# Attention and mixture of experts on one core: which engine makes the hidden halves of the first experts, and when the gate's exponential runs

### Which function is being tuned?

```
x = x + attention(q = layernorm(x) @ Wq.T, k = v = ctx @ Wq.T, causal)   # softmax(q k / sqrt(128)) v
f = layernorm(x)
gates = softmax(f @ gate_W);  cw = the two largest of 8, divided by their sum, else 0
for e in range(8):
    h   = relu(f @ W1[e] + b1[e])            # 128 -> 256
    f_out += cw[:, e] * (h @ W2[e] + b2[e])  # 256 -> 128;  f_out starts as f
x = x + f_out
```

### What was edited?

Gate's exponential moves from slot 29 to slot 30 on ScalarE, which is behind the evictions of the next group's first expert. The first experts of groups 1 to 3 leave FULL and are split; both of their subtractions are GpSimd's, and ScalarE evicts both tiles twice. One list served both "both subtractions on GpSimd" and "VectorE makes the float32 relu of the first tile"; it is now two. Expert 2 of group 1 and expert 1 of group 2 leave both lists: ScalarE makes all four evictions, and GpSimd and VectorE take one subtraction each.

```diff
-    FULL = ((0, 3), (0,), (0,), (0, 7))
-    TWO_ON_POOL = ((2,), (2, 3), (1, 3, 7), ())
+    FULL = ((0, 3), (), (), (7,))
+    TWO_ON_POOL = ((2,), (0, 3), (0, 3, 7), (0,))
+    RELU_ON_DVE = ((2,), (3,), (3, 7), ())
...
+    def relu_on_dve(g, e):
+        return e in RELU_ON_DVE[g]
+
     def relus(g, e):
-        return up_to(two_on_pool, g, e)
+        return up_to(relu_on_dve, g, e)
...
-        X_OUT, KEYS_OUT, VALUES_OUT, EXPS, PROBS_OUT, X_HI, GATE_EXP = 11, 13, 15, 16, 18, 26, 29
+        X_OUT, KEYS_OUT, VALUES_OUT, EXPS, PROBS_OUT, X_HI, GATE_EXP = 11, 13, 15, 16, 18, 26, 30
...
-                    if c == 0 and two_on_pool(g, e):
+                    if c == 0 and relu_on_dve(g, e):
                         nc.scalar.activation(h_hi[:, C * (e % 2), :], psH[0][:, :], ACT.Relu, bias=bias,
...
-                    if two_on_pool(g, e):
+                    if relu_on_dve(g, e):
                         pool.wait_ge(h0_ready, relus(g, e))
...
-                if two_on_pool(g, e):
+                if relu_on_dve(g, e):
                     dve.wait_ge(h_ready, (g * E + e) * C + 1)
...
-                elif is_split(g, e):
+                elif is_split(g, e) and not two_on_pool(g, e):
                     i = C * (e % 2) + 1
```

### What did one profiled run look like?

The page is one execution under the profiler, slowest core; times in us unless marked ns, Lnnn a source line. Parts: engine busy times, 40 slices in busy tenths (PEclk is TensorE's granted clock), DMA queues, the critical chain, the costliest instruction groups (busy, mean ns, idle before and its releaser), DMA issues. The chain is left out here.

```text
span 126.8 us, 3324 instructions
## 1 busy us (share of the span) xinstructions
PE 119.6 (94%) x1191; PEld 89.5 (71%) x1191; DVE 104.5 (82%) x404; ACT 93.1 (73%) x191; POOL 59.1 (47%) x62
## 2 busy tenths in 40 slices
PE   6987899999999999999999999799999999999991
PEld 2584686679768668779669778588676777776690
DVE  0619999897999999996999999748999999566682
ACT  4348477997779927995799847894999287989830
POOL 7199454335165950329357540456248613445300
PEclk9999999999999999999999999999999999999999
DMA  2999920000000000200000002000000002000002
GB/s 80 310 293 308 301 64 8 0 0 0 5 0 0 0 8 0 83 5 0 0 0 5 0 0 78 13 0 0 3 5 3 5 0 83 3 5 0 0 0 83
DMA packets 9904, 5.54 MB, mean 44 GB/s; under 512 B 504, under 2 KB 9888, under 8 KB 9888
## 3 DMA queue, kind: packets, MB, share of 16 engines
q1 hardware_dynamic: 9744, 5.27, 14.9%
q10 hardware_dynamic: 144, 0.07, 0.2%
HBM read 4.28 MB, written 1.05 MB: 42 GB/s over the span
## 5 line engine op out<-in xcount | busy, mean ns | idle before, releaser
L728 POOL TENSOR_TENSOR h_lo<-h,h_hi 128x512 f16<-128x512 f32 x23 | 27.5, 1195 | 43.4 <-ACT h L603 26.2
L603 ACT ACTIVATE h<-psH,b1T 128x512 f32<-128x512 f32 x58 | 39.3, 686 | 0.2 <-PE psH L414 0.2
L602 ACT ACTIVATE h_hi<-psH,b1T 128x512 f16<-128x512 f32 x46 | 31.6, 687 | 10.0 <-PE psH L414 10.0
L915 DVE SCALAR_TENSOR_TENSOR acc<-psY,weight_y,acc 128x128 f32<-128x128 f32 x125 | 35.1, 342 | 1.6 <-PE psY L435 1.4
L410 PE MATMUL psH<-x_hi,w_hi 128*128 128x512 f16 x62 | 23.5, 379 | 1.1 <-DVE h L894 0.7
L435 PE MATMUL psY<-w_hi,h_hi 128*128 128x128 f16 x208 | 24.6, 219 | 0.0
L435 PE MATMUL psY<-w_lo,h_hi 128*128 128x128 f16 x208 | 24.6, 219 | 0.0
L414 PE MATMUL psH<-x_lo,w_hi 128*128 128x512 f16 x62 | 23.5, 379 | 0.0
L411 PE MATMUL psH<-x_hi,w_lo 128*128 128x512 f16 x62 | 23.5, 379 | 0.0
L899 DVE TENSOR_TENSOR h_lo<-h,h_hi 128x512 f16<-128x512 f32 x20 | 13.7, 687 | 7.1 <-ACT h L603 6.9
L435 PEld LDWEIGHTS psY<-w_hi,h_hi 128*128 128x128 f16 x208 | 16.6, 98 | 2.6
(11 more groups left out here) (191 smaller groups left out, 201.8 us busy)
## 6 DMA issues: line engine op xcount, KB each, us to landing
w_sb<-in_L_ffn_W_dram SPq DMA_DIRECT2D x8, 256.0 KB, 4.8
out_dram<-acc SPq DMA_DIRECT2D x3, 256.0 KB, 2.3
x_sb<-in_x_dram SPq DMA_DIRECT2D x2, 256.0 KB, 4.5
ctx_sb<-in_ctx_dram SPq DMA_DIRECT2D x2, 256.0 KB, 4.8
x_sb<-in_x_dram SPq DMA_DIRECT2D x1, 512.0 KB, 6.8
ctx_sb<-in_ctx_dram SPq DMA_DIRECT2D x1, 512.0 KB, 7.7
out_dram<-acc SPq DMA_DIRECT2D x2, 128.0 KB, 1.8
wq_sb<-in_L_xattn_Wq_dram ACTq DMA_DIRECT2D x1, 64.0 KB, 2.8
```

The source lines that it names most:

```text
L602: nc.scalar.activation(h_hi[:, C * (e % 2) + c, :], psH[c][:, :], ACT.Relu, bias=bias, scale=scale)
L603: nc.scalar.activation(h[:, C * (e % 2) + c, :], psH[c][:, :], ACT.Relu, bias=bias, scale=scale).then_inc(h_ready, 1)
L728: nc.gpsimd.tensor_tensor(h_lo[:, i, :], h[:, i, :], h_hi[:, i, :], ALU.subtract).then_inc(hlo0_ready, 1)
L915: last = nc.vector.scalar_tensor_tensor(out=o, in0=y, scalar=weight_y[:, g % 2, t, e:e + 1], in1=o, op0=ALU.mult, op1=ALU.add)
```

### How long did it take before?

| what | value |
|---|---|
| time, median of 2 runs | 129.84 us (128.73 and 130.94) |
| the profiled execution's own time | 128.54 us |
| its span | 126.8 us |
| TensorE multiplications busy | 119.6 us (94%) |
| VectorE busy | 104.5 us (82%) |
| ScalarE busy | 93.1 us (73%) |
| GpSimd busy | 59.1 us (47%) |
| eviction of a hidden tile on ScalarE (L603) | 686 ns, a new one every 0.57 us |
| subtraction for h_lo: GpSimd (L728), VectorE (L899) | 1195 ns, 687 ns |
| ScalarE idle before gate's exponential (L580) | 6.6 us in 4 times, longest 2.4 us |
| last attention exponential of group 2 (L569) | from 80.83 to 81.22 us |
| granted TensorE clock | full in every slice |

### What did the forecast say?

The prediction took TensorE to bound the part that changes. Gains of 0.1 us in group 1, 0.6 us in group 2 and 0.45 plus 0.15 us in group 3 sum to 1.3 us: 128.5 us, range 127.1 to 129.8 us.

### Faster or slower?

Change in run time: +0.6%.

| | before | changed |
|---|---|---|
| time, median | 129.25 us (33 runs, from 127.98) | 129.87 us (34 runs, from 128.43) |
| ratio | | 1.006, 95% interval 1.0034 to 1.0086 |
| profiled execution: time, span | 128.54, 126.8 us | 129.72, 127.9 us |
| TensorE begins the last expert's hidden product | 119.28 us | 118.79 us |
| last VectorE instruction begins | 124.17 us | 123.68 us |

The change makes the kernel 0.6% slower. Ratios leave out executions over 1.5% above the fastest of their kernel, among them two of the kernel changed at 140.18 and 306.12 us.

What follows compares the result with a forecast made beforehand.

Steps and rivals of the forecast that it cites:

- group 3's term: Group 3, with no attention behind it: 0.45 us kept from the second product, and 0.15 us from the earlier evictions.
- The sum of the groups: TensorE's gains kept in groups 1, 2 and 3, together 1.3 us.
- A float32 second product costs 0.45 us more than one in halves: TensorE, groups 1 to 3: 1.79 us in float32, 1.34 us in halves; 0.45 us a group, 1.35 us in three.
- Group 1 keeps little: Group 1: TensorE waits for the last attention exponential, which hangs on evictions that don't move; 0.1 us of 0.45 kept.
- Group 2 keeps 0.6 us: Group 2: relu moves to ScalarE, last exponential from 81.22 to 81.8 us, transposes end near 82.05 instead of 82.66 us.
- The evictions fit where ScalarE waited for the gate: Group starts: eight more ScalarE evictions, 4.6 us in all, are paid by its 2.07 us idle wait before gate's exponential.
- The strongest way to the other side: Groups 1 and 2: hidden products of experts 2 and 3 wait for evictions, costing 2.3 us; kernel takes 130.8 us.

### Why was the prediction wrong?

The forecast was 128.5 us (127.1 to 129.8 us), a gain of 1.3 us on a kernel of 129.84 us, which was the median of two executions; over 33 it is 129.25 us. The kernel changed took 129.87 us, ratio 1.006 (1.0034 to 1.0086): slower, and a little outside the range.

**Main cause of the outcome.** The kernel lost its time after its last multiplication, in the last store. Splitting three experts gives TensorE 51 more instruction records, and with them a tenth 16 KB fetch of instructions. In the two profiles of the kernel changed this fetch ran from 124.52 to 126.03 us and from 124.78 to 126.16 us, and the store's first packet had begun 0.1 us ahead of it. The store is spread over 16 DMA engines; 34 of its 544 packets, as many as one engine's share, went only when the fetch had ended. So the last packet came 3.44 and 3.33 us after the start of the last VectorE instruction, where the kernel before has 1.85 us: 1.6 us lost, against 0.49 us won by the engines, which is the 1.1 us that the profiled span grew. (The medians are 0.6 us apart: the profiled execution of the kernel before, 128.54 us, is one of its shorter ones.) With 78 TensorE instructions more in the warm-up the fetch came at 118.2 us, the tail was 1.85 us again, and the kernel took 128.15 us, 0.9946 of before (0.9906 to 0.9986). The same kind of padding in the kernel before (8, 24, 54 and 126 more) gave 0.9983 to 0.9992 with no interval clear of 1.

The engines' gain is small but steady: from its first hidden product to its last TensorE took 98.32 to 98.36 us in four profiles of the kernel changed (as it is twice, with 24 and with 78 more) and 98.86 to 98.91 us in four of the kernel before (as it is, with 8, 24 and 126 more).

The Trainium skill, page "Runtime: NRT & Kernel Launch", section on instruction fetch mechanics, says that instruction memory is refilled in blocks of 16 KiB and that crossing a block is "mostly hidden". The traces agree on the size (0.16 MB in 10 packets), and a tenth fetch clear of the store was hidden (the kernel before with 24, 54 and 126 more instructions kept 0.9983 to 0.9992); beside the last store it was not hidden, it cost 1.6 us.

**The step that cost most** is a term that the sum never had: the prediction ended at TensorE's last product and put the change of the tail behind it at nothing, without a reason. It measured 1.6 us (3.44 us, 1.85 us before). The second step that failed is group 3's term, forecast at 0.6 us and measured at -0.1 us; it is told below.

**The sum of the groups.** Forecast: 0.1 us in group 1, 0.6 us in group 2, 0.6 us in group 3. Measured by TensorE's lead over the kernel before at each next group's start and at the last product, it was 0.13, 0.52 and -0.12 us:

- A float32 second product costs 0.45 us more than one in halves: right. The distance from expert 1's to expert 2's hidden product in group 3 fell from 3.08 to 2.64 us.
- Group 1 keeps little, since the transposes wait for an exponential that doesn't move: right. That exponential began at 53.67 us, before at 53.63 us, and the group kept 0.13 us.
- Group 2 keeps 0.6 us, as the relu leaves VectorE and the exponentials take over as the limit: right in both parts. Second product of expert 1 at 81.95 us, forecast 82.05 us; the lead grew from 0.09 to 0.61 us by group 3. The last exponential ended at 81.63 us, forecast 81.8 us, before 81.22 us.
- Group 3 keeps its 0.45 us and 0.15 us more: wrong, the term was -0.1 us. The 0.44 us was won and 0.56 us was given back one expert later. The first expert's two subtractions, new on GpSimd, run beside gate's steps on VectorE: the scan took 1.06 us (0.23 us before) and a later step 0.87 us (0.20 us), each to the end of a GpSimd subtraction. VectorE's lower part of expert 1 was late, and TensorE came to its multiplications with it 1.40 us after the start of that second product, 0.89 us before. With GpSimd's subtractions for the first experts cut to 4 columns, both steps were short again and the last product came 0.52 us earlier.
- The evictions fit where ScalarE waited for the gate: right. With gate's exponential put back in its old slot ScalarE idled 2.07 us again, and the last expert's product began 1.40 us later than in the kernel changed.

So the engines gained 0.49 us and not 1.3 us. The prediction took eight more evictions on ScalarE for the only price; the four more subtractions on GpSimd (66 instructions, 62 before) it put at nothing, and it didn't ask whom they hold up. The Trainium skill, page "SBUF — State Buffer", section "Who interferes with whom", has the rule: a VectorE instruction with two inputs in SBUF and a GpSimd instruction that reads SBUF take turns on a shared port, and the later one waits for the whole of the other. The trace agrees: the scan and the later step have two such inputs, and the step between them, with one input in PSUM, kept its 0.19 us. It agrees too where a VectorE subtraction and a GpSimd addition begin within 0.01 us of each other (the kernel before with 54 more instructions and without): once VectorE took 1.82 us and GpSimd 1.27 us, once 0.69 and 1.81 us.

**The strongest way to the other side**, that evictions would fill ScalarE behind the exponentials of groups 1 and 2 and cost 2.3 us, did not happen: TensorE's lead grew by 0.13 us in group 1 and by 0.52 us in group 2, and before its hidden products it idled 0.4 us in the whole kernel. That the kernel came out slower, as this rival had it, was by another mechanism.

**What stays open.** What sets the start of the fetch: the kernel changed and the one with the exponential in its old slot have the same TensorE instructions, and it began 0.8 us behind the last VectorE instruction in one and 1.3 us ahead of it in the other. The number of records alone doesn't place it: the kernel before with 54 more instructions has 2558 records, three more than the kernel changed, and its fetch began 0.9 us ahead of the start of TensorE's last multiplication, where the kernel changed has it 1.3 us behind. What holds the engine: with 24 more instructions in the kernel changed the store's packets had been running for 0.97 us when the fetch's packet began, none of the last 34 had gone, and the loss was 1.9 us; the fetch's packet itself took 0.96 us. No padding of the kernel before brought the fetch into its store (8, 24, 54 and 126 more were tried), so the collision is shown in kernels with the change only. And the kernel before varies from 127.98 to 131.06 us: in the one late execution that was profiled, with 54 more instructions, VectorE's subtraction lost 1.13 us to GpSimd's addition; whether all its late executions are of this kind isn't shown, nor why 24 of 76 were above 129.9 us without padding and 1 of 40 with it.

### What carries over to other kernels?

Ask what a change does behind the last useful instruction: look in the DMA view for instruction packets beside the last store, and if one is there, some idle instructions at the start move it (here 78 were worth 1.1%, 24 were not a sure shift). When work goes to GpSimd, ask which VectorE instructions run at that time; a cheap step of 0.2 us can take 1.1 us, and of two instructions that begin together either can be the one that waits. Time won ahead of a chain of exponentials is kept only as far as the chain itself moves.

### What did the runs show of the hardware that was not expected?

- A single 16 KB instruction fetch beside a store of 256 KB goes with 34 of the store's 544 packets, one engine's share, being held until the fetch has ended, and the store's end comes 1.5 to 1.9 us later (tail 3.33, 3.44 and 3.76 us, 1.85 us without). In one of the three the hold began at least 0.97 us before the fetch's packet.
- A VectorE and a GpSimd instruction that begin within 0.01 us of each other can go either way: 0.69 and 1.81 us in the kernel before, 1.82 and 1.27 us in it with 54 more instructions, where TensorE then came 1.13 us later to its last hidden product.
- A program's length matters by blocks: 8 more TensorE instructions (2512 records) made no tenth fetch, 24 (2528 records) made one.
- Cutting warm-up multiplications into narrower ones of the same columns seems to cost time: the first hidden product moved by 0.49 us for 54 and 0.79 us for 126 more instructions (two profiles of one kernel differ by 0.20 us).
